# A transformer layer on one core: token-0 constants added by matmuls, and the turn of probabilities ahead of the scores

## The chip, the cores and the metric

The kernel runs on one core of one Trainium2 chip. The metric is device time of the whole program in microseconds (us); 640.14 us is the median of three runs of the kernel before (638.88 to 641.88).

## The reference

Eight sequences of 256 tokens with 192 features go through one layer: embedding, attention with two-dimensional relative positions, a feed-forward block. Cut to what matters here:

```python
h = tok(x)                                     # embedding and position, [8, 256, 192]
q, k, v = layernorm(h) @ qkv_w.T               # 12 heads of 64
r_p_k = tab_kv[iv] + tab_kh[ih]                # [256, 256, 64], row and column distance
attn = softmax((q @ k.T + einsum("qd,qkd->qk", q, r_p_k)) * 64 ** -0.5)
r_p_v = tab_vv[iv] + tab_vh[ih]
out = attn @ v + einsum("qk,qkd->qd", attn, r_p_v)
h = h + out @ proj_w.T + proj_b
h = h + gelu(layernorm(h) @ in_weight.T + in_bias) @ out_weight
```

`iv` and `ih` are the clipped distances of rows and of columns in a grid of 15 columns and 17 rows; token 0 has index 0 to and from every token. So key 0 has the constant vector `tab_kv[0] + tab_kh[0]` added for every query, and value 0 the constant `tab_vv[0] + tab_vh[0]`. These are the token-0 constants.

## The kernel before, in words

The engines are PE (TensorE), DVE (VectorE), ACT (ScalarE), POOL (GpSimd) and SP, which issues transfers. Each has a program of its own in one file (`build`, from line 177), and semaphores alone hold them together; an engine does its instructions in the order they stand in. There is no scheduler: the order is written out by `plan` (L44) and by the loops named `batch` on each engine.

Products that must be nearly exact in 32 bits are split: a value is a high part in the matmul's rounded type (`fp32r`) and a low part, its difference from the whole (`high_low`, L174). ACT makes the high part, DVE the low part, always in this order, out of the same PSUM bank.

A batch is one sequence. It has twelve steps, one for each head, and the steps go in pairs, since the scores of two heads are computed together. For heads s and s+1 (s even) the stations are:

- `scores` on PE (L1009): 16 matmuls into two banks.
- `maxima` on DVE (L846), one for each head, and `exps` on ACT (L682), two halves for each head, which leaves the probabilities P and their sums.
- `invert_sums` on DVE (L851), then `scale` on POOL (L518), which multiplies P by the inverted sums.
- `turn_p` on PE (L1026) (T for short): four transposes into one bank, `pt_bank`. It waits for POOL's product (`probs_scaled`) and for the low half of the head before (`pt_lo_ready`), which frees the bank.
- `move_pt` on ACT (L692) makes PT_hi, `low_pt` on DVE (L855) makes PT_lo.
- `values` on PE (L1036): six matmuls with V into `u_bank`. It waits for PT_lo of its head, and for OT and WT of the head before, which free that bank.
- `move_ot` on ACT (L699) copies WT (sums by relative position) and OT (the output), `move_wt` on DVE (L861) makes the low part of WT.

A head is turned two steps after its scores (`TURN`), and multiplied with V three steps after (`WEIGH`). Behind each step come tiles of other work that fill PE's time, listed by `plan`: of the next batch x (normalised input, turned), q, k, v and the relative keys a (by row) and b (by column); of the batch before the relative values c0, r1, c1 and the output projection o; of the batch itself r0. They share four banks in turn, so a tile is filled only when the tile four places earlier has been moved out (`fill`, L1070; `evacuate`, L564). The a and b tiles are carried by SP's transfers (`place_front`, L434) to `rel_whole`, and POOL's `place_rel` (L492) splits them for the next batch's scores.

The token-0 constants are added by DVE in the PSUM bank, before ACT may copy the tile: for k a column of each of two head pairs (L600), for v the first row (L623). ACT waits for that (`t0_added`, L595 and L617).

In an even step the three engines go through a pair in this order:

```python
scores(b, s // 2); turn_p(s - 2); values(s - 3); side(tl)        # PE
exps(b, s); move_pt(s - 2); exps(b, s + 1); move_ot(s - 3)       # ACT
maxima(b, s); maxima(b, s + 1); low_pt(s - 2); move_wt(s - 3)    # DVE
```

and in an odd step `turn_p(s - 2); values(s - 3); side(tl)` on PE, with the inversions of both heads on DVE. Batch 0 and batch 7 stand alone; batches 1 to 6 are three turns of a hardware loop of two batches. The feed-forward block follows.

Of the kernel before, what the change touches and what calls it, by code (L numbers as in the profile page):

```python
# [10 lines left out]
ALU = mybir.AluOpType  # L11
# [32 lines left out]
def plan(with_tail, with_front):  # L44
# [19 lines left out]
    front(5, ("a", 3), ("b", 0), ("b", 1))
    tail(6, ("c1", 0))
    front(6, ("b", 2), ("v", 1))
    tail(7, ("c1", 1), ("c1", 2))
    front(7, ("k", 1))
    tail(8, ("o", 0))
    tail(9, ("o", 1))  # L70
    put(9, ("r0", 0))
    put(10, ("r0", 1), ("r0", 2))
    front(10, ("v", 2))
    front(11, ("k", 2), ("v", 3))
    put(11, ("r0", 3))
# [101 lines left out]
def build(nc, tok, etab, pe, qkw, proj_w, proj_b, key_a, key_b, key_t0, val_rel, val_t0, key_hot, val_hot,  # L177
          ident_in, w1_in, b1_in, w2_in, out):
    with ExitStack() as ctx:
# [14 lines left out]
        unused = sb("unused", [128, 1])  # L194

# [27 lines left out]
        with ExitStack() as early:  # L223
# [11 lines left out]
            pe_sb = sb_early("pe_sb", [128, TC, D])  # L235
        raw = [raw_sb[:, c * CHUNK:c * CHUNK + CHUNK] for c in range(6)]
# [71 lines left out]
        t0_added = {kind: sem("t0_added_" + kind) for kind in ("k", "v")}  # L308
# [69 lines left out]
        last_c0, last_rel, last_out = last_tail[:3], last_tail[3:8], last_tail[8:]  # L378
# [25 lines left out]
        def _(sp):  # L404
# [7 lines left out]
            for e in range(2):  # L412
# [5 lines left out]
                sp.dma_start(key_t0_sb[r, :], key_t0).then_inc(ld_t0, 16)  # L418
            sp.dma_start(val_t0_sb[:], val_t0.rearrange("(o a) d -> o a d", o=1)).then_inc(ld_t0, 16)
# [52 lines left out]
        def _(pool):  # L472
# [38 lines left out]
            pool.wait_ge(low_set, 4)  # L511
# [52 lines left out]
        def evacuate(eng, on_act, b, kind, j, bk):  # L564
# [24 lines left out]
            if kind in ("q", "k"):  # L589
# [705 lines left out]
```

## Time and profile before

| what | value |
|---|---|
| median of three runs | 640.14 us |
| the profiled execution | 644.05 us |
| its span in the profile | 642.2 us |
| mean granted clock of TensorE | 0.891 |
| PE matmuls busy | 538.8 us, 84% |
| DVE busy | 382.8 us, 60% |
| ACT busy | 335.5 us, 52% |
| POOL busy | 184.1 us, 29% |

The profile is of one execution. Busy time of PE counts matmuls that are pipelined, so 84% does not say how much PE could still take. The granted clock is the share of TensorE's full clock that it was given in a stretch: 1.00 is 2.4 GHz, 0.50 is 1.2 GHz. A row of the timeline has the start in us from the span's start, the duration, the engine, the line of the program, the operation, what it writes and reads, and in brackets how long the engine had been idle and who ended that.

### The profile page before, as it was taken

How to read it: one execution, taken by the hardware profiler on the slowest of the kernel's cores; microseconds unless marked ns; L12 is line 12 of the kernel's file. 1: busy time of each engine (PE TensorE's matmuls, PEld its weight loads, DVE VectorE, ACT ScalarE, POOL GpSimd, SP SyncE). 2: the span in 40 equal slices, each digit the busy share in tenths (PEclk: the TensorE clock that was granted, in tenths of full speed). 3: DMA queues.
4: the chain of work that ended last, by engine and by line, in shares of the span. 5: the costliest groups of instructions: out<-in, count | busy, mean ns of one | idle time of the engine just before them, and what ended most of it. 6: DMA issues, size and time to landing. Idle time of an engine off the chain costs nothing.

```text
span 642.2 us, 12532 instructions
## 1 busy us (share of the span) xinstructions
PE 538.8 (84%) x4432; PEld 502.0 (78%) x4432; DVE 382.8 (60%) x941; ACT 335.5 (52%) x926; POOL 184.1 (29%) x177
## 2 busy tenths in 40 slices
PE   4777987898798869888888788977897779789997
PEld 4776877887698758877788677966897768679997
DVE  5744467665765566666665656667665766763221
ACT  4365765564546445663665546564654554634331
POOL 4607134222431341224221441225122534100000
PEclk9978977988897898899789969997978886779999
DMA  9441110020001100110002000300030200000001
GB/s 211 77 83 55 27 23 2 3 44 7 2 2 28 23 6 2 26 25 2 1 6 46 3 4 2 50 2 1 1 47 4 86 2 2 2 1 12 26 26 37
DMA packets 14177, 16.13 MB, mean 25 GB/s; under 512 B 7581, under 2 KB 11876, under 8 KB 13892
## 3 DMA queue, kind: packets, MB, share of 16 engines
q1 hardware_dynamic: 13962, 15.17, 11.8%
q8 instruction: 39, 0.64, 0.4%
q14 instruction: 32, 0.26, 0.1%
q10 hardware_dynamic: 144, 0.07, 0.0%
HBM read 7.36 MB, written 2.36 MB: 15 GB/s over the span
## 4 chain that ended last, share of the span: by engine, by line
PE 35%; DVE 26%; ACT 20%; issue 11%; SPq 4%; POOL 2%; DMA 1%; DVEq 1%; ACTq 1%; POOLq 0%
ACT P L687 9%; PE bank L1003 9%; DVE OT L653 8%; PE bank L1187 5%; PE bank L1127 5%; DVE negmax L848 4%; PE bank L1058 4%; ACT PT_hi L696 4%; PE bank L1022 3%; PE bank L1032 3%; DVE PT_lo L174 3%; PE bank L1045 2%; ACT WT L703 2%; DVE V_lo L174 2%; DVE WT L174 2%
## 5 line engine op out<-in xcount | busy, mean ns | idle before, releaser
L521 POOL TENSOR_TENSOR P<-P,rden 128x512 f32<-128x512 f32 x96 | 98.5, 1042 | 340.4 <-DVE rden L853 340.4
L687 ACT ACTIVATE P<-bank,negmax 128x256 f32<-128x256 f32 x192 | 89.6, 477 | 114.2 <-DVE negmax L848 114.2
L1032 PE MATMUL bank<-ident,P 128*128 128x128 f32 x384 | 68.5, 306 | 51.7 <-DVE PT_lo L174 48.1
L1032 PEld LDWEIGHTS bank<-ident,P 128*128 128x128 f32 x384 | 46.0, 152 | 66.1 <-issue 55.4
L174 DVE TENSOR_TENSOR PT_lo<-bank,PT_hi 128x512 fp32r<-128x512 f32 x96 | 65.6, 684 | 50.4 <-ACT PT_hi L696 49.4
L653 DVE TENSOR_TENSOR OT<-bank,OT 64x225 f32<-64x225 f32 (+2 forms) x224 | 84.5, 377 | 4.6 <-PE bank L1052 0.3
L848 DVE TENSOR_REDUCE negmax<-bank 128x2 f32<-128x512 f32 x96 | 61.6, 683 | 26.7 <-PE bank L1022 26.4
L1045 PE MATMUL bank<-PT_hi,V_hi 128*128 128x256 f32 x192 | 68.0, 354 | 10.0 <-ACT OT L705 7.6
L1058 PE MATMUL bank<-q_hi,key_hi 128*34 128x90 f32 (+3 forms) x272 | 62.4, 253 | 4.8 <-DVE k_lo L174 3.9
L1058 PE MATMUL bank<-q_lo,key_hi 128*34 128x90 f32 (+3 forms) x272 | 62.4, 253 | 0.0
L1003 PE MATMUL bank<-x_hi,wa_hi 128*128 128x256 f32 x192 | 59.1, 317 | 3.7 <-DVE x_lo L174 2.9
L1058 PE MATMUL bank<-q_hi,key_lo 128*34 128x90 f32 (+3 forms) x272 | 62.1, 253 | 0.0
L174 DVE TENSOR_TENSOR WT<-bank,WT 32x256 fp32r<-32x256 f32 x96 | 40.5, 422 | 33.6 <-ACT WT L703 31.7
L696 ACT ACTIVATE PT_hi<-bank 128x512 fp32r<-128x512 f32 x96 | 57.0, 593 | 4.7 <-PE bank L1032 4.3
L1047 PE MATMUL bank<-PT_lo,V_hi 128*128 128x256 f32 x192 | 59.2, 308 | 0.0
L1046 PE MATMUL bank<-PT_hi,V_lo 128*64 128x256 f32 x192 | 59.0, 307 | 0.0
L1052 PE MATMUL bank<-WT,val_sb 96*64 96x90 f32 (+1 forms) x528 | 56.8, 262 | 0.4
L1045 PEld LDWEIGHTS bank<-PT_hi,V_hi 128*128 128x128 f32 x192 | 41.3, 215 | 19.5 <-ACT OT L705 15.7
L1003 PE MATMUL bank<-x_hi,wa_lo 128*128 128x256 f32 x192 | 55.4, 299 | 0.0
L1052 PEld LDWEIGHTS bank<-WT,val_sb 96*64 96x64 f32 x528 | 52.3, 154 | 1.5 <-DVE OT L653 0.9
L1127 PE MATMUL bank<-pw_sb,OT 128*128 128x192 f32 x192 | 43.9, 393 | 2.3 <-DVE OT L653 2.3
L703 ACT ACTIVATE WT<-bank 64x256 fp32r<-64x256 f32 x96 | 36.7, 382 | 17.1 <-PE bank L1047 14.6
(101 smaller groups left out, 1300.2 us busy)
## 6 DMA issues: line engine op xcount, KB each, us to landing
rel_whole<-rel_stage SPq DMA_DIRECT2D x32, 96.0 KB, 3.4
rel_whole<-rel_stage SPq DMA_DIRECT2D x32, 90.0 KB, 2.9
out<-OT SPq DMA_DIRECT2D x8, 192.0 KB, 1.9
raw_sb<-in_qkw SPq DMA_DIRECT2D x3, 384.0 KB, 8.0
raw_sb<-in_qkw SPq DMA_DIRECT2D x6, 192.0 KB, 7.9
val_raw<-in_val_rel SPq DMA_DIRECT2D x3, 264.0 KB, 5.5
pw_sb<-in_proj_w SPq DMA_DIRECT2D x1, 576.0 KB, 4.2
rel_whole<-in_w SPq DMA_DIRECT2D x1, 576.0 KB, 4.5
```

Of the source, the lines that this page charges most:

```text
L174: return eng.tensor_tensor(low, whole, high.bitcast(F32), ALU.subtract)
L521: pool.tensor_tensor(P[h % 3][:], P[h % 3][:], rden[:, h % 4, :].unsqueeze(2).to_broadcast([128, TC, S]), ALU.mult).then_inc(probs_scaled, 1)
L653: ins = eng.tensor_tensor(dst, src, dst, ALU.add)
L687: ins = act.activation(P[h % 3][:, t, :], score_bank[h % 2][:, t * S:t * S + S], ACT.Exp, bias=negmax[:, h % 4, t:t + 1], accum_out=den[:, ...
L696: act.activation(PT_hi[h % 2][:], pt_bank[:, :].rearrange("p (k q) -> p k q", k=TC), ACT.Copy).then_inc(pt_hi_ready, 1)
L848: dve.tensor_reduce(negmax[:, h % 4, :], score_bank[h % 2][:, :].rearrange("p (t s) -> p t s", t=TC), AX.X, ALU.max, negate=True).then_inc ...
L1003: ins = mm(out_t, *((x, wt) if x_stays else (wt, x)), start=(n == 0), stop=(n == len(terms) - 1))
L1032: ins = pe_.transpose(pt_bank[:, k * S + t * 128:k * S + t * 128 + 128], P[h % 3][:, t, k * 128:k * 128 + 128], ident[:])
L1045: mm(U, V_hi[p][:, k, h, :], PT_hi[h % 2][:, k, :], start=(k == 0), stop=False)
L1052: return mm(out_t, val_sb[:, g * DH:g * DH + DH], sums, start=True, stop=True)
L1058: ins = mm(out_t, key[:, cols], queries(q[b.par]), start=(n == 0), stop=(n == len(terms) - 1))
L1127: ins = mm(G[:, 0:D], OT[p][:, r, j * 128:j * 128 + 128], pw_sb[:, r, :], start=(r == 0), stop=(r == PAIRS - 1))
```

## The change

Three things are done.

1. The token-0 constants are added by matmuls. Three constant tiles are made once: `key_t0` and `val_t0`, which hold the high part in one row and the low part in another, and `at_0`, which is one in these two rows at token 0. A k tile gets two matmuls more (128 weight columns, two moving columns), a v tile of the first 128 tokens one more (384 columns). DVE's additions in PSUM and ACT's waits for them are gone, and one small transfer loads what three did.
2. In an even step T comes ahead of the scores on PE, PT_hi ahead of the first exponential on ACT, and WT and OT ahead of the second; on DVE PT_lo comes ahead of the maxima.
3. `plan` lists the tiles in other steps.

```diff
     tail(0, ("c0", 0))
     front(0, ("x", 0))
...
-    front(3, ("a", 0), ("k", 0))
+    front(3, ("a", 0), ("a", 1), ("k", 0))
...
@@ project, on PE
-            def project(out_t, x_stays, xs, w, ws):
+            def project(out_t, x_stays, xs, w, ws, more=()):
...
                 for n, (x, wt) in enumerate(terms):
+                    if n == len(terms) - 1:
+                        for part, stays, moves in more:
+                            mm(part, stays, moves, start=False, stop=False)
                     ins = mm(out_t, *((x, wt) if x_stays else (wt, x)), start=(n == 0), stop=(n == len(terms) - 1))
@@ fill, on PE
+                        more = [(G[:, r * S:r * S + 2], key_t0[:], at_0[:, 0:2])] if kind == "k" else ()
+                        ins = project(G[:, r * S:r * S + S], False, slice(0, S), w_qkv, slice(n0, n0 + 128), more)
...
+                    more = [(G[:, 0:6 * DH], at_0[:], val_t0[:])] if t0 == 0 else ()
@@ evacuate, on ACT and DVE
-                    if kind == "k":
-                        eng.wait_ge(t0_added["k"], b.at(TILES["k"], j + 1))
...
-                if kind == "k":
-                    first = whole[:, :, 0]
-                    eng.tensor_scalar(first, first, key_t0s[:, 0:1], None, ALU.add).then_inc(t0_added["k"], 1)
...
-                    v0 = whole_v[0:1]
-                    eng.tensor_tensor(v0, v0, val_t0s[0:1, :].unsqueeze(1).to_broadcast([1, 6, DH]),
-                                      ALU.add).then_inc(t0_added["v"], 1)
@@ batch, on ACT
+                    behind(b, s, TURN, move_pt)
                     if s % 2 == 0:
                         exps(b, s)
-                    behind(b, s, TURN, move_pt)
+                    behind(b, s, WEIGH, move_ot)
                     if s % 2 == 0:
                         exps(b, s + 1)
-                    behind(b, s, WEIGH, move_ot)
@@ batch, on DVE
+                    if s % 2 == 1:
+                        invert_sums(b, s - 1)
+                    behind(b, s, TURN, low_pt)
                     if s % 2 == 0:
                         maxima(b, s)
                         maxima(b, s + 1)
                     else:
-                        invert_sums(b, s - 1)
-                    behind(b, s, TURN, low_pt)
-                    if s % 2 == 1:
                         invert_sums(b, s)
@@ batch, on PE
+                    behind(b, s, TURN, turn_p)
                     if s % 2 == 0:
                         scores(b, s // 2)
-                    behind(b, s, TURN, turn_p)
```

The tiles of a batch in the middle, step by step:

| step | before | after |
|---|---|---|
| 0, 1 | x, c0, c0; q, q | c0, x; c0, q, q |
| 2, 3 | q, c0, v; r1, a, k | c0, q; r1, a, a, k |
| 4, 5 | r1, r1, a, a; r1, a, b, b | r1, r1, a; r1, a, v, b |
| 6, 7 | c1, b, v; c1, c1, k | b; c1, b, k |
| 8, 9 | o; o, r0 | c1, c1, v; r0, o, r0 |
| 10, 11 | r0, r0, v; k, v, r0 | o, k; v, v, r0, r0 |

On PE, batch 0, heads 6 and 7: the second half of the scores (L1022, then L1028), the turn of head 4 (L1032, then L1038) and the first product with V of head 3 (L1045). Before:

```order
L1022 MATMUL bank<-k_hi,q_hi 128x256 x2
L1022 MATMUL bank<-k_hi,q_lo 128x256 x2
L1022 MATMUL bank<-k_lo,q_hi 128x256 x2
L1022 MATMUL bank<-key_hot_sb,rel 128x256 x2
L1032 MATMUL bank<-ident,P 128x128 x4
L1045 MATMUL bank<-PT_hi,V_hi 128x256
```

And now, from the last matmul of a b tile (L1064) to the first half of the scores:

```order
L1064 MATMUL bank<-q_hi,key_lo 30x17x6
L1038 MATMUL bank<-ident,P 128x128 x4
L1028 MATMUL bank<-k_hi,q_hi 128x256 x2
L1028 MATMUL bank<-k_hi,q_lo 128x256 x2
L1028 MATMUL bank<-k_lo,q_hi 128x256 x2
L1028 MATMUL bank<-key_hot_sb,rel 128x256 x2
```

The turn has moved from behind the scores to ahead of them; what it waits for now holds the scores too.

On ACT, batch 0, heads 8 and 9: exponentials (L687, then L678), PT_hi (L696, then L687), WT and OT, behind a copy of k. Before:

```order
L571 ACTIVATE k_hi<-bank 128x512
L687 ACTIVATE P,den<-bank,negmax 128x256 x2
L696 ACTIVATE PT_hi<-bank 128x512
L687 ACTIVATE P,den<-bank,negmax 128x256 x2
L703 ACTIVATE WT<-bank 64x256
L705 ACTIVATE OT<-bank 64x256
```

And now:

```order
L574 ACTIVATE k_hi<-bank 128x512
L687 ACTIVATE PT_hi<-bank 128x512
L678 ACTIVATE P,den<-bank,negmax 128x256 x2
L694 ACTIVATE WT<-bank 64x256
L696 ACTIVATE OT<-bank 64x256
L678 ACTIVATE P,den<-bank,negmax 128x256 x2
```

PT_hi no longer stands behind an exponential, and WT and OT stand behind one of the two.

On DVE, batch 0, steps 10 and 11: maxima (L848, then L842), PT_lo, the low part of WT, the inversions (L853, then L847), k_lo, V_lo. Before:

```order
L848 TENSOR_REDUCE negmax<-bank 128x2 x2
L174 TENSOR_TENSOR PT_lo<-bank,PT_hi 128x512
L174 TENSOR_TENSOR WT<-bank,WT 32x256
L653 TENSOR_TENSOR OT<-bank,OT 64x3x3x25 x4
L174 TENSOR_TENSOR V_lo<-bank,V_hi 128x384
L853 RECIPROCAL rden<-den 128x2
L174 TENSOR_TENSOR PT_lo<-bank,PT_hi 128x512
L853 RECIPROCAL rden<-den 128x2
L174 TENSOR_TENSOR WT<-bank,WT 32x256
L600 TENSOR_SCALAR bank<-bank,key_t0s 128x2
L174 TENSOR_TENSOR k_lo<-bank,k_hi 128x512
```

And now:

```order
L175 TENSOR_TENSOR PT_lo<-bank,PT_hi 128x512
L842 TENSOR_REDUCE negmax<-bank 128x2 x2
L175 TENSOR_TENSOR WT<-bank,WT 32x256
L175 TENSOR_TENSOR k_lo<-bank,k_hi 128x512
L847 RECIPROCAL rden<-den 128x2
L175 TENSOR_TENSOR PT_lo<-bank,PT_hi 128x512
L847 RECIPROCAL rden<-den 128x2
L175 TENSOR_TENSOR WT<-bank,WT 32x256
L175 TENSOR_TENSOR V_lo<-bank,V_hi 128x384 x2
```

PT_lo of the even head stands ahead of the maxima, the addition for k is gone, and less work of tiles stands ahead of the first inversion.

## Rows read from the trace of the kernel before

**Rows 1.** Waits, whole span: engine, line, releaser: total us, times, longest.
```profile
PE bank L1032 <- DVE PT_lo L174: 48.1, 32, 3.0
...
ACT k_hi L571 <- DVE bank L600: 46.1, 24, 3.9
```

**Rows 2.** Windows: length, PE, PEld, DVE, ACT, POOL busy, clock, DMA.
```profile
372.00:437.50 65.50, 57.24 (x499) 52.56 (x497) 42.97 (x103) 36.61 (x105) 18.03 (x18) 0.91 0.09 14
```

**Rows 3.** Waits of PE in two batches in the middle (303.6 to 437.5).
```profile
PE bank L1032 <- DVE PT_lo L174: 12.3, 8, 2.4
PE bank L1045 <- ACT OT L705: 2.3, 6, 0.4
PE bank L991 <- DVE hn L823: 2.3, 1, 2.3
PE bank L1022 <- DVE k_lo L174: 2.2, 1, 2.2
```

**Rows 4.** Timeline, heads 4 and 5 of such a batch.
```profile
328.33 1.28 DVE L848 TENSOR_REDUCE negmax<-bank 128x2 f32<-128x512 f32 x2
...
329.04 0.47 ACT L687 ACTIVATE P<-bank,negmax 128x256 f32<-128x256 f32 x1 [1.35 <-DVE negmax L848]
...
329.96 0.59 ACT L696 ACTIVATE PT_hi<-bank 128x512 fp32r<-128x512 f32 x1
...
330.59 0.69 DVE L174 TENSOR_TENSOR PT_lo<-bank,PT_hi 128x512 fp32r<-128x512 f32 x1 [0.98 <-ACT PT_hi L696]
...
331.42 0.63 PE L1032 MATMUL bank<-ident,P 128*128 128x128 f32 x4 [1.63 <-DVE PT_lo L174]
...
332.43 0.55 PE L1045 MATMUL bank<-PT_hi,V_hi 128*128 128x256 f32 x1 [0.38 <-ACT OT L705]
```

**Rows 5.** Windows of the same batch, by the granted clock (columns as above).
```profile
309.50:315.00 5.50, 5.37 (x24) 5.11 (x25) 4.30 (x11) 2.49 (x6) 2.09 (x3) 0.50 0.00 0
...
332.30:338.20 5.90, 5.77 (x53) 5.66 (x55) 3.44 (x13) 3.56 (x10) 2.05 (x2) 0.50 0.30 33
...
351.50:354.00 2.50, 0.13 (x2) 0.14 (x2) 1.27 (x2) 2.46 (x10) 0.00 (x0) 1.00 0.01 3
```

**Rows 6.** Timeline at full clock: scores, turn, V, maxima, c, b and V tiles.
```profile
315.48 0.39 PE L1022 MATMUL bank<-k_hi,q_hi 64*128 64x256 f32 x2
...
316.63 0.66 PE L1032 MATMUL bank<-ident,P 128*128 128x128 f32 x4
...
316.90 1.28 DVE L848 TENSOR_REDUCE negmax<-bank 128x2 f32<-128x512 f32 x2
...
317.04 0.36 PE L1045 MATMUL bank<-PT_hi,V_hi 128*128 128x256 f32 x1
...
317.83 0.28 PE L1003 MATMUL bank<-x_hi,wa_hi 128*128 128x256 f32 x1
...
340.75 0.65 PE L1052 MATMUL bank<-WT,val_sb 96*64 96x102 f32 x5
...
342.65 0.38 PE L1003 MATMUL bank<-wa_hi,x_hi 128*128 128x384 f32 x1
...
343.56 0.60 PE L1032 MATMUL bank<-ident,P 128*128 128x128 f32 x4
```

**Rows 7.** Timeline, the normalised input on DVE at the start of a batch.
```profile
303.64 1.75 DVE L823 TENSOR_SCALAR hn<-h_sb,mv,rstd 128x192 f32 x2
```

**Rows 8.** Timeline of the beginning: moments, deviation, first relative tile.
```profile
29.28 1.04 DVE L811 BATCH_NORM_AGGREGATE mv<-stats 128x2 f32<-128x6 f32 x14
...
32.57 0.29 ACT L673 ACTIVATE rstd<-mv,eps_sb 128x14 f32<-128x14 f32 x1
...
34.28 0.97 ACT L571 ACTIVATE rel_stage<-bank 34x450 f32<-34x450 f32 x2
```

**Rows 9.** Timeline, scores of heads 4 and 5, POOL's products of 2 and 3.
```profile
324.65 0.39 PE L1022 MATMUL bank<-k_hi,q_hi 64*128 64x256 f32 x2
...
324.86 2.04 POOL L521 TENSOR_TENSOR P<-P,rden 128x512 f32<-128x512 f32 x2 [8.95 <-DVE rden L853]
```

More of the change, by code:

```diff
@@ L52, in plan @@
     front = lambda s, *tiles: put(s, *tiles) if with_front else None
+    tail(0, ("c0", 0))
     front(0, ("x", 0))
-    tail(0, ("c0", 0), ("c0", 1))
+    tail(1, ("c0", 1))
     front(1, ("q", 0), ("q", 1))
+    tail(2, ("c0", 2))
     front(2, ("q", 2))
-    tail(2, ("c0", 2))
-    front(2, ("v", 0))
     tail(3, ("r1", 0))
-    front(3, ("a", 0), ("k", 0))
+    front(3, ("a", 0), ("a", 1), ("k", 0))
     tail(4, ("r1", 1), ("r1", 2))
-    front(4, ("a", 1), ("a", 2))
+    front(4, ("a", 2))
     tail(5, ("r1", 3))
[L64 to L70, printed above, removed]
-    put(9, ("r0", 0))
[L72 to L75, printed above, removed]
+    front(5, ("a", 3), ("v", 0), ("b", 0))
+    front(6, ("b", 1))
+    tail(7, ("c1", 0))
+    front(7, ("b", 2), ("k", 1))
+    tail(8, ("c1", 1), ("c1", 2))
+    front(8, ("v", 1))
+    put(9, ("r0", 0))
+    tail(9, ("o", 0))
+    put(9, ("r0", 1))
+    tail(10, ("o", 1))
+    front(10, ("k", 2))
+    front(11, ("v", 2), ("v", 3))
+    put(11, ("r0", 2), ("r0", 3))
     return steps
@@ L307, in build @@
         moved_hi = {kind: sem("moved_hi_" + kind) for kind in ("x", "q", "k", "v")}
-        t0_added = {kind: sem("t0_added_" + kind) for kind in ("k", "v")}
+        t0_cleared = sem("t0_cleared")
+        t0_high = sem("t0_high")
         front_dma = sem("front_dma")
@@ L789, in _ @@
             dve.memset(eps_sb[:], EPS).then_inc(eps_set, 1)
+            dve.memset(ones[:], 1.0).then_inc(low_set, 1)
+            for t in (key_t0, val_t0, at_0):
+                dve.memset(t[:].bitcast(F32), 0.0).then_inc(t0_cleared, 1)
             for r, low in ((0, 0.0), (REL, 1.0), (2 * REL, 0.0), (3 * REL, 1.0)):
@@ L898, in _ @@
                 if step == 1:
-                    dve.wait_ge(ld_t0, 16 * 3)
-                    dve.tensor_tensor(key_t0s[:], key_t0_sb[:, 0:1], key_t0_sb[:, 1:2], ALU.add).then_inc(t0_ready, 1)
-                    dve.tensor_tensor(val_t0s[:], val_t0_sb[:, 0, :], val_t0_sb[:, 1, :], ALU.add).then_inc(t0_ready, 1)
-                    dve.wait_ge(t0_ready, 2)
+                    dve.wait_ge(ld_t0, 16)
+                    dve.tensor_tensor(t0_sum[:], t0_sb[:, :, 0, :], t0_sb[:, :, 1, :], ALU.add).then_inc(t0_ready, 1)
+                    dve.wait_ge(t0_ready, 1)
+                    dve.wait_ge(t0_cleared, 3)
+                    each = (key_t0[:].rearrange("p (e d) -> p e d", d=DH), val_t0[:].rearrange("p (e d) -> p e d", d=DH))
+                    for n, t0 in enumerate(each):
+                        dve.tensor_copy(t0[0:1], t0_sum[:, n:n + 1, :].to_broadcast([1, t0.shape[1], DH])).then_inc(t0_high, 1)
+                    dve.tensor_copy(at_0[0:1, 0:1], ones[0:1, 0:1]).then_inc(t0_high, 1)
+                    dve.tensor_copy(at_0[REL:REL + 1, 0:1], ones[REL:REL + 1, 0:1]).then_inc(t0_high, 1)
+                    dve.wait_ge(t0_high, 4)
+                    for n, t0 in enumerate(each):
+                        high_low(dve, t0[REL:REL + 1], t0_sum[:, n:n + 1, :].to_broadcast([1, t0.shape[1], DH]),
+                                 t0[0:1]).then_inc(t0_ready, 1)
                 side(tl)
```

30 lines of the change are left out of this document (14 added, 16 removed).

## The prediction

> **What bounds the kernel now.** I read the list of waits first, since no engine fills the span. TensorE (PE) is stopped longest by one cause: a turn of probabilities that waits for the low half PT_lo of the head before it, 48.1 us in 32 waits [rows 1]. Then the windows by batch: a batch of about 66 us has PE busy 57.24 us at a mean granted clock of 0.91 [rows 2], so a batch loses time in two ways, by PE standing still and by PE running at half its clock. The waits of two batches in the middle split the standing still [rows 3]: 12.3 us PT_lo, 2.3 us OT, 2.3 us hn, 2.2 us at the seam of the loop. Per batch: 6.15, 1.15, 1.15, and 1.1 that stays.
>
> Why PT_lo is late shows in one pair of heads [rows 4]. For pair (4, 5) VectorE (DVE) starts the maxima at 328.33; the first exponential starts at 329.04 (+0.71); the copy PT_hi of head 2, turned long ago, is queued behind it on ScalarE (ACT) and starts at 329.96; PT_lo starts at 330.59; the turn of head 3 at 331.42, after 1.63 us of idle PE. From maxima to that turn it is 3.09 us, to the products with V of head 2 (they wait for OT too) at 332.43 it is 4.10 us.
>
> The clock is the second loss. It is 0.50, the lower level of 1.2 GHz, from 309.5 to 315.0 and from 332.3 to 338.2; the second spell begins right after that wait, while PE rested through 2.4 us from 351.5 with the clock at 1.00 and no fall behind it [rows 5]. So a wait makes a spell likely and not certain.
>
> **The parts of the change.**
>
> *Order within a pair.* I write T, S, V for turn, scores, products with V. PE now does S(s, s+1), T(s-2), V(s-3), tiles, then T(s-1), V(s-2), tiles. After the change T(s-2) stands ahead of S, PT_hi ahead of the first exponential, PT_lo ahead of the maxima. At full clock [rows 6] S takes 1.15 us (315.48 to 316.63), T 0.41, V 0.79, a V tile 0.91 (342.65 to 343.56). Old chain from the start of S: maxima at 316.90, which is +1.42, T(s-1) not before 1.42 + 3.09 = 4.5, V(s-2) not before 5.5. New chain from the start of T(s-2): PT_hi at 0.67, PT_lo at 1.3 to 2.0 (it takes 0.69 in [rows 4]), so T(s-1) is free at 2.1; maxima at 2.0, exponential 2.7 to 3.63, WT and OT (0.4 each) to 4.43, low WT to 4.5, V(s-2) not before 4.6. PE's own work ahead of V(s-2) is 0.41 + 1.15 + 0.79 + 0.41 = 2.8 us and the even step's tiles E. The wait left is 1.8 - E. The wait for PT_lo goes; late next is V(s-2), for OT and WT.
>
> *Waits left, pair by pair (a batch in the middle).* Steps 2, 4, 8, 10 hold tiles for more than 1.8 us, so no wait there. Step 6 keeps one tile, b1: a c tile (0.65) and a b tile took 1.90 together (340.75 to 342.65), so b1 is about 1.3 and the wait 0.5 us. In step 3 the first a tile needs q_lo of the third q tile; ACT copies that q tile behind both exponentials, at about 5.4 us of the pair, which makes q_lo ready at 6.75; PE is there near 5.9 and waits 0.9 us. Step 0 is the worst. DVE normalises hn there, 1.75 us [rows 7], and PE waited 2.3 for it [rows 3]. After the change DVE still ends the last tiles some 2.1 us behind PE, hn is ready at 3.85, x, now behind one c0 tile, waits 1.1; PT_lo (to 4.55) and the maxima (5.2) follow hn, then the exponential (6.2), WT and OT (7.0), so V(10), for which PE is ready at 5.1, waits 2.0; behind the second exponential and the x copies x_lo is ready at 9.6, and the first q tile, due at 8.4, waits 1.3. Sum: 0.5 + 0.9 + 1.1 + 2.0 + 1.3 = 5.8 us against 6.15 + 1.15 + 1.15 = 8.45 now. Gain 2.65 a batch.
>
> *Token-0 constants on PE.* Added per batch: six matmuls of 128 weight columns for k, two of 384 columns for V. The nearest rows [rows 6]: a turn is four of 128 weight columns in 0.41, 0.10 each; a V tile is five in 0.91, 0.18 each. So 0.6 + 0.36, about 0.95 us, all on PE; bounds nothing (inside a wait) and twice that (at half clock). Removed: the additions on DVE and ACT's waits for them, 46.1 us for k_hi [rows 1], all off PE's own chain in the middle, where k and V are needed steps later; I count nothing there, but it is what lets DVE reach PT_lo and the maxima in time.
>
> *The clock.* A spell costs up to half of its PE time, 2.7 to 2.9 us [rows 5], less what it hides of waits; I take 2.0. The spell behind the wait in pair (4, 5) should go, as the new order leaves no wait there; the one in step 0 and 1 should stay. One spell less: 2.0 us.
>
> *A batch in the middle:* 2.65 - 0.95 + 2.0 = 3.7, times six is 22. Bounds: about -1 (half the gain in waits, 1.3, no spell gone, the additions at half clock, 1.9) to +7.3 (both spells go, 1.7 + 2 x 2.8).
>
> *Beginning.* On ACT the copies of k, the deviation (32.57), the exponential's table and the first copy of rel_stage (34.28) are queued behind one another [rows 8], and the copies of k wait for DVE's additions [rows 1]. Without the additions ACT has the k tiles copied by then, and the square root comes right behind the aggregation, which starts at 29.28, takes 1.04 and itself moves 0.9 forward: at 29.5 in place of 32.57 [rows 8]. Everything up to the first placing follows: 3 us. The few new small operations on DVE there stand in for the two that loaded the constants; the transfers become one from three. I take both at nothing, between -1 and +1 (PE first needs the constants in the first k tile, microseconds later).
>
> *First and last batch.* In the last batch no front tiles fill the steps, so the chain governs each of six pairs: 5.5 - 4.6 = 0.9, less c tiles that move to odd steps; 0.75 x 6 = 4.5. In batch 0 tiles move from even to odd steps while T waits for the first products; 1.5, between 0 and 4.5.
>
> *Order on GpSimd (POOL).* Its products are needed by T, which is now ahead of S. In the pair above the first product, begun at 324.86, ended near 325.9, while S had begun at 324.65 [rows 9]: it would have held S. By the chain above each first product is 0.75 to 2.2 us early after the change, since DVE's side work ahead of its reciprocal shrinks. I take nothing, with 1.25 us a pair as the other end (a rival). SP's placing transfers start when the a and b tiles are moved, the last of them one step later, and are used three steps on: nothing.
>
> *Sum:* 22 + 3 + 4.5 + 1.5 = 31 us. The profiled execution took 644.05 us, 1.85 more than its span; 613 is left. It lies 3.9 above the median of the runs, 640.14, so 609 as a median.
>
> **Rivals.**
>
> *The clock stays up.* If both spells of a batch go, a batch gains up to 7.3 us: 44 + 9 = 53, 587 us. For it: far fewer waits in the middle pairs. Against it: over 4 us of waits stay in steps 0 and 1. The Trainium skill, page "TensorE: Matmul & The Clock Gate", section "Part 1: The HAM clock gate", says that the throttled state is the default and that sustained activity releases it; read strictly, a batch without long rests would run at 2.4 GHz throughout and 587 would be the time. The trace agrees in part: the rest from 351.5 was followed by no fall, the shorter one before 331.42 was [rows 4, 5]. Chance 0.13.
>
> *The wait only moves.* PE rests as long at V(s-2) and at the tiles as it did at T(s-1), and the spells stay: the batches give nothing, and 3 us of the beginning with some 4 at the ends leave 633. For it: V(s-2) hangs on the same ACT queue, and the old order already shows 2.3 us of such waits [rows 3]. Chance 0.17.
>
> *Scores shut in behind POOL (slower).* T holds S until POOL's product is there. It decides where DVE's reciprocal comes over a microsecond later than I reckon. At the 1.25 us seen, in six pairs of six batches: 45 us against the gain of 31: 640 - 31 + 45 = 654. Against it: each pair's reciprocals then have less ahead of them. Chance 0.10.
>
> *It doesn't do what it says.* T(s-2) itself waits for PT_lo(s-3), so put first it may stand where T(s-1) stood, and S with it: no change, 640. In the chain that PT_lo is done over a microsecond before. Chance 0.08.
>
> **Numbers.** The forecast has 0.52, with 609 us. Faster by over 0.5% (about what a measurement of this kernel can tell from no change, 3.2 us) takes forecast, full clock and moved wait: 0.82; same 0.08; slower 0.10. The range reaches from 587, the full clock, to 636, which takes in the moved wait and the bound of -1 a batch (640 + 6 - 9 = 637).
>
> **What would show it.** Right: PE's wait for PT_lo falls from 48 us to under 10; waits for OT, WT, x_lo and hn grow to about 4 us in steps 0 and 1 of a batch; a batch takes 62 to 63 us in place of 66; one spell of half clock each instead of two or three; rel_stage is first written near 31. Wrong: PE waiting for POOL ahead of a turn in most pairs, or ACT's wait for the maxima moving one to one into a wait of V; a batch still at 66 us.

## The result, and the profile after

The changed kernel takes 606.55 us (median of 4 runs, 605.73 to 607.83) against 641.01 (638.88 to 642.8) for the kernel before beside it: a ratio of 0.9465, 95% interval 0.9429 to 0.9502, so 34 us faster. 609.0 was forecast, in a range of 587 to 636. The profiled execution took 607.01 us, its span 605.2, at a mean granted clock of 0.932 (before 644.05, 642.2 and 0.891). Medians, here and below, are of all executions; the ratios leave out those that fell into a slower state (four of the eleven of e1, one of the six of e11).

The waits of TensorE (PE) in the changed kernel, whole span: total us, times, longest. They answer to [rows 1].

```profile
PE bank L1051 <- ACT OT L696: 17.8, 24, 1.9
PE bank L1038 <- POOL P L524: 9.9, 5, 5.4
PE bank L1009 <- DVE x_lo L175: 7.9, 8, 2.0
...
PE bank L994 <- DVE hn L817: 6.1, 6, 2.0
PE bank L1064 <- DVE q_lo L601: 5.8, 7, 0.9
PE bank L1137 <- DVE OT L644: 5.8, 8, 2.3
PE bank L1038 <- DVE PT_lo L175: 4.7, 4, 2.2
...
PE bank L1009 <- DVE val_t L175: 3.7, 1, 3.7
```

The 48.1 us for PT_lo are 4.7 now. In their place stand shorter waits for OT and for the tiles' inputs (x_lo, q_lo, hn). POOL ahead of a turn has grown, to 9.9 us in five waits, 5.4 at the longest (before 3.0 in three, 1.2 at the longest), and val_t, one of the new constants, is new.

Windows, columns as in [rows 2]: the same two batches in the middle, first of the kernel before (from the scores of one batch to those of the second next), then of the changed kernel, with its two spells of half clock, which answer to [rows 5].

```profile
300.67:434.56 133.89, 113.91 (x986) 105.01 (x984) 86.72 (x207) 73.22 (x210) 40.11 (x39) 0.90 0.09 14
```

```profile
293.00:300.00 7.00, 5.80 (x29) 5.69 (x29) 4.54 (x12) 4.12 (x12) 3.00 (x3) 0.51 0.01 2
357.00:365.00 8.00, 6.77 (x40) 6.26 (x40) 4.54 (x11) 3.58 (x8) 3.00 (x3) 0.57 0.01 3
...
287.12:410.44 123.32, 110.71 (x1001) 103.21 (x1000) 82.67 (x197) 75.06 (x210) 40.20 (x39) 0.94 0.10 15
```

Two batches take 10.6 us less. PE is busy 3.2 us less although it has more matmuls, since it runs at half clock for less of the time (mean granted clock 0.94 in place of 0.90); by the waits of these windows it stands 12.5 us in place of 19.4 (after: OT 4.6, the seam of the loop 2.1, x_lo 1.8, q_lo 1.6, hn 1.2, the o tiles 1.0, other 0.2).

By the first matmul of the scores of each batch the difference of the spans splits like this:

| stretch | before, us | after, us | gain | forecast |
|---|---|---|---|---|
| start to the first scores | 49.77 | 53.09 | -3.3 | +3 |
| batch 0 | 49.2 | 52.25 | -3.0 | +1.5 |
| batches 1 to 6 | 403.0 | 365.1 | +37.9 | +22 |
| batch 7 and the rest | 140.2 | 134.7 | +5.5 | +4.5 |
| sum | 642.2 | 605.2 | +37.0 | +31 |

The sum came out near; two of its four terms have the wrong sign, and the largest is off by 16 us. So the time alone doesn't say that the reasons were right. The first row is uncertain by about a microsecond: in six other runs with the changed beginning (e1, e2, e4, e7, e11, e12) the first scores came between 51.92 and 53.35 us, in three with the old one (e3, e5, e9) between 49.12 and 49.40.

### The profile page after: what moved, and what is told of

Same layout as the page of the kernel before. It is cut to its first block, busy times and chain, and to the rows that moved or that the text cites. A ratio compares the mean times of both kernels' runs of the same rounds, so it can differ in the third digit from the quotient of the medians.

```text
span 605.2 us, 12643 instructions
## 1 busy us (share of the span) xinstructions
PE 524.3 (87%) x4496; PEld 491.4 (81%) x4496; DVE 372.4 (62%) x910; ACT 342.5 (57%) x926; POOL 185.0 (31%) x177
## 3 DMA queue, kind: packets, MB, share of 16 engines
q1 hardware_dynamic: 13802, 15.17, 12.8%
## 4 chain that ended last, share of the span: by engine, by line
PE 46%; DVE 18%; ACT 17%; issue 11%; SPq 4%; POOL 2%; DMA 1%; DVEq 0%; ACTq 0%; POOLq 0%
PE bank L1009 18%; ACT P L678 7%; PE bank L1064 6%; PE bank L1137 6%; PE bank L1197 5%; DVE negmax L842 5%; DVE OT L644 4%; PE bank L1028 3%; DVE PT_lo L175 3%; ACT WT L694 3%; PE bank L1038 2%; PE bank L1051 2%; ACT k_hi L574 2%; PE bank L1058 1%; SPq L445 1%
## 5 line engine op out<-in xcount | busy, mean ns | idle before, releaser
L678 ACT ACTIVATE P<-bank,negmax 128x256 f32<-128x256 f32 x192 | 89.3, 470 | 90.4 <-DVE negmax L842 89.2
L1051 PE MATMUL bank<-PT_hi,V_hi 128*128 128x256 f32 x192 | 64.3, 335 | 19.6 <-ACT OT L696 17.8
L1038 PE MATMUL bank<-ident,P 128*128 128x128 f32 x384 | 62.1, 286 | 19.1 <-POOL P L524 9.9
L687 ACT ACTIVATE PT_hi<-bank 128x512 fp32r<-128x512 f32 x96 | 57.2, 596 | 36.5 <-PE bank L1038 36.0
L1064 PE MATMUL bank<-q_hi,key_hi 128*34 128x90 f32 (+3 forms) x272 | 61.2, 250 | 5.8 <-DVE q_lo L601 5.8
L842 DVE TENSOR_REDUCE negmax<-bank 128x2 f32<-128x512 f32 x96 | 61.6, 682 | 5.5 <-PE bank L1028 5.2
L1051 PEld LDWEIGHTS bank<-PT_hi,V_hi 128*128 128x128 f32 x192 | 37.5, 195 | 32.8 <-ACT OT L696 23.1
L1038 PEld LDWEIGHTS bank<-ident,P 128*128 128x128 f32 x384 | 45.5, 148 | 22.2 <-POOL P L524 13.1
L1064 PE MATMUL bank<-q_lo,key_hi 128*34 128x90 f32 (+3 forms) x272 | 61.5, 252 | 0.0
L1064 PE MATMUL bank<-q_hi,key_lo 128*34 128x90 f32 (+3 forms) x272 | 61.0, 251 | 0.0
L1053 PE MATMUL bank<-PT_lo,V_hi 128*128 128x256 f32 x192 | 55.3, 288 | 0.0
L1052 PE MATMUL bank<-PT_hi,V_lo 128*64 128x256 f32 x192 | 55.2, 288 | 0.0
L1058 PEld LDWEIGHTS bank<-WT,val_sb 96*64 96x64 f32 x528 | 50.8, 149 | 1.4 <-DVE OT L644 0.9
L1009 PEld LDWEIGHTS bank<-x_hi,wa_hi 128*128 128x128 f32 x192 | 40.4, 210 | 13.3 <-issue 13.3
L1009 PE MATMUL bank<-x_lo,wa_hi 128*128 128x256 f32 x144 | 43.8, 304 | 0.0
```

The lines of the kernel that those rows point to most:

```text
L678: ins = act.activation(P[h % 3][:, t, :], score_bank[h % 2][:, t * S:t * S + S], ACT.Exp, bias=negmax[:, h % 4, t:t + 1], accum_out=den[:, ...
L687: act.activation(PT_hi[h % 2][:], pt_bank[:, :].rearrange("p (k q) -> p k q", k=TC), ACT.Copy).then_inc(pt_hi_ready, 1)
L842: dve.tensor_reduce(negmax[:, h % 4, :], score_bank[h % 2][:, :].rearrange("p (t s) -> p t s", t=TC), AX.X, ALU.max, negate=True).then_inc ...
L1009: ins = mm(out_t, *((x, wt) if x_stays else (wt, x)), start=(n == 0), stop=(n == len(terms) - 1))
L1038: ins = pe_.transpose(pt_bank[:, k * S + t * 128:k * S + t * 128 + 128], P[h % 3][:, t, k * 128:k * 128 + 128], ident[:])
L1051: mm(U, V_hi[p][:, k, h, :], PT_hi[h % 2][:, k, :], start=(k == 0), stop=False)
```

## The experiments

All ratios are to the kernel before, run beside them on the same chip (its median was 640.7 to 643.2 us).

| kernel | median, us | ratio, 95% interval |
|---|---|---|
| the change | 606.55 | 0.9465 [0.9429, 0.9502] |
| e1 scores first on PE | 645.8 | 1.0037 [0.9992, 1.0081] |
| e2 constants alone | 604.6 | 0.9431 [0.9396, 0.9466] |
| e3 order and new table, without the constants | 612.3 | 0.9545 [0.9506, 0.9584] |
| e4 the change with the old table | 593.1 | 0.9251 [0.9219, 0.9284] |
| e5 order alone, old table | 618.5 | 0.9636 [0.9610, 0.9663] |
| e6 constants prepared early | 602.35 | 0.9386 [0.9357, 0.9414] |
| e7 POOL's order in batch 0 | 603.5 | 0.9403 [0.9373, 0.9433] |
| e9 k_lo behind the maxima, else as before | 612.3 | 0.9569 [0.9542, 0.9596] |
| e11 old tail half of the table | 602.1 | 0.932 [0.9263, 0.9377] |
| e12 old front half of the table | 599.0 | 0.931 [0.9265, 0.9355] |
| e10 the version they point to | 582.5 | 0.9063 [0.9015, 0.9111] |

**The parts of the change, taken apart.** Four kernels, e1 to e4.

e1, in the changed kernel, on PE:

```diff
-                    behind(b, s, TURN, turn_p)
                     if s % 2 == 0:
                         scores(b, s // 2)
+                    behind(b, s, TURN, turn_p)
```

> The changed kernel, but TensorE does the scores of a pair ahead of the turn again; ScalarE, VectorE, the table and the constants stay as changed. Theory A (TensorE's order carries the gain in the middle): the maxima now stand on VectorE behind a low half whose turn begins 1.15 us later, so the products with V come 1.15 us later in every pair whose tiles don't cover it; with about three such pairs in each of eight batches 28 us come back and the time is 620 to 637 us, with more half-clock time than the 82 us of the changed kernel. Theory B (the copy PT_hi ahead of the exponentials and the constants carry it, the turn may stand on either side): 603 to 611 us. Rival in batch 0: TensorE's 5.4 us wait for GpSimd ahead of the second pair's scores goes, 3 us at most, whichever theory holds.

Measured 645.8 us: all of the gain is gone, more than theory A gave. PE's and ACT's waits in it:

```profile
PE bank L1051 <- ACT OT L696: 45.2, 33, 1.8
...
ACT PT_hi L687 <- PE bank L1038: 93.5, 49, 5.7
```

PE waits 45.2 us for OT ahead of the products with V, against 17.8 in the changed kernel, and ACT 93.5 us for the turn ahead of the copy PT_hi, against 36.0. That copy is first on ACT now, and PT_lo first on VectorE (DVE), so exponentials and maxima stand behind a turn that the old place on PE makes late. The three engines' orders belong together. The long wait ahead of the second pair's scores in batch 0 did go (from the first pair's scores to the second's it is 3.92 us in place of 7.7), but the second pair then took 13.88 in place of 10.04: nothing was won there.

e2, in the kernel before: PE's additions and DVE's preparation, as in the change; the order on PE, ACT and DVE and the table untouched.

```diff
-                    eng.tensor_scalar(first, first, key_t0s[:, 0:1], None, ALU.add).then_inc(t0_added["k"], 1)
...
+                        more = [(G[:, r * S:r * S + 2], key_t0[:], at_0[:, 0:2])] if kind == "k" else ()
...
```

> The kernel before with the token-0 constants added by TensorE, and nothing else: old order on all engines, old table. Theory A (the order carries the gain; the constants cost TensorE 0.95 us a batch and 3 us at the beginning): 640 to 652 us, and TensorE's wait for PT_lo stays above 40 us. Theory B (ScalarE's 46 us of waiting for VectorE's additions was the cause of late exponentials and copies): 612 to 628 us, the wait for PT_lo below 30 us.

Measured 604.6: theory B's side, and below its range; its reason, ACT's 46 us, is answered by e9 below. The part that I had counted as a cost on PE and at nothing on the other engines gives as much alone as the whole change.

e3, in the kernel before: the new order on three engines and the new table, the constants as before.

```diff
+                    behind(b, s, TURN, turn_p)
                     if s % 2 == 0:
                         scores(b, s // 2)
-                    behind(b, s, TURN, turn_p)
...
```

> The kernel before with the new order on TensorE, ScalarE and VectorE and the new table, but the token-0 constants added by VectorE as before. Theory A (the order carries the gain and the constants cost): 600 to 612 us, and the first scores come at 50 us as before, not at 53. Theory B (the constants are needed for it): ScalarE's wait for the additions stays near 46 us and holds the exponentials behind it; 622 to 640 us. My prediction called the constants that which lets VectorE reach the low half in time, which would lie between, 612 to 622 us.

Measured 612.3: at the edge between theory A and the value in between. The first scores come at 49.40 us, as in the kernel before. So the order with its table, too, gives most of the gain without the constants.

e4, in the changed kernel: the old table.

```diff
-    tail(0, ("c0", 0))
     front(0, ("x", 0))
-    tail(1, ("c0", 1))
+    tail(0, ("c0", 0), ("c0", 1))
...
```

> The changed kernel with the old table of tiles by step. Theory A (order within a pair): 604 to 616 us. Theory C (the table, which brings tiles to the steps where a pair has no other cover): 620 to 640 us, with longer waits for OT or WT where the new table has put tiles, in steps 6 and 7 above all.

Measured 593.1, 13.5 us below the change and below theory A's range: the new table costs time. The waits in steps 6 and 7 that theory C asked for are not there.

**Why the constants give so much.** In the kernel before, the stretch of [rows 4] once more, with what stands ahead of the maxima. DVE, then ACT:

```profile
323.04 0.55 DVE L623 TENSOR_TENSOR bank<-bank,val_t0s 1x384 f32<-1x384 f32 x1
324.15 0.56 DVE L174 TENSOR_TENSOR V_lo<-bank,V_hi 128x384 fp32r<-128x384 f32 x1 [0.56 <-ACT V_hi L571]
...
325.93 0.78 DVE L653 TENSOR_TENSOR OT<-bank,OT 64x225 f32<-64x225 f32 x2
326.75 0.23 DVE L600 TENSOR_SCALAR bank<-bank,key_t0s 128x2 f32<-128x2 f32 x1
327.72 0.69 DVE L174 TENSOR_TENSOR k_lo<-bank,k_hi 128x512 fp32r<-128x512 f32 x1 [0.75 <-ACT k_hi L571]
...
327.09 0.60 ACT L571 ACTIVATE k_hi<-bank 128x512 fp32r<-128x512 f32 x1 [1.23 <-DVE bank L600]
```

PE began this pair's scores at 324.65 [rows 9] and was through at 325.86, but the maxima begin at 328.33 [rows 4]. DVE comes to a k tile behind its other work, adds the constant, stands 0.75 us until ACT has copied k_hi (ACT waited 1.23 for the addition), subtracts, and only then reaches the maxima. It is two engines handing one tile back and forth, with the critical instruction queued behind it. A V tile did the same to DVE just before: 0.55 us for the addition at 323.04, then 0.56 until ACT had copied V_hi. The same pair with the constants alone (e2), DVE, then ACT and PE:

```profile
306.25 0.56 DVE L174 TENSOR_TENSOR V_lo<-bank,V_hi 128x384 fp32r<-128x384 f32 x1
...
308.03 0.78 DVE L643 TENSOR_TENSOR OT<-bank,OT 64x225 f32<-64x225 f32 x2
308.89 0.69 DVE L174 TENSOR_TENSOR k_lo<-bank,k_hi 128x512 fp32r<-128x512 f32 x1
309.50 1.28 DVE L841 TENSOR_REDUCE negmax<-bank 128x2 f32<-128x512 f32 x2
311.75 0.69 DVE L174 TENSOR_TENSOR PT_lo<-bank,PT_hi 128x512 fp32r<-128x512 f32 x1 [0.97 <-ACT PT_hi L686]
...
308.19 0.60 ACT L573 ACTIVATE k_hi<-bank 128x512 fp32r<-128x512 f32 x1 [0.83 <-PE bank L1008]
...
312.86 0.51 PE L1037 MATMUL bank<-ident,P 128*128 128x128 f32 x3
```

ACT copies k_hi as soon as PE has filled the tile, DVE doesn't stand, the maxima start 1.42 us after the scores' start at 308.08, and the turn at 312.86 has no wait. From the scores' start to the maxima it was 3.68 us before, 2.26 more. Of these, 0.93 were gained back ahead of k_lo (the addition of 0.23 and the stand of 0.75) and 1.10 ahead of V_lo (0.55 and 0.56); the rest, 0.2, is that PE's k tile is that much longer in e2, so that its scores start later. Here the copy PT_hi still stands behind an exponential, as in [rows 4]: that alone doesn't make PT_lo late.

The pair is no special case. In a batch of the kernel before, PE waited for PT_lo in the pairs that begin with heads 0, 4, 8 and 10, for 1.3, 1.6, 2.4 and 0.8 us; the pairs 4 and 8 follow the k tiles of steps 3 and 7. In the same batch of e2 the waits of pairs 4 and 8 are gone and those of 0 and 10 stay, 1.3 and 0.8; over the whole span 19.7 us of the 48.1 are left.

e9 tries this without the constants on PE and without the new order. In the kernel before, the addition stays; only k_lo goes behind the maxima of the next pair:

```diff
                     eng.tensor_scalar(first, first, key_t0s[:, 0:1], None, ALU.add).then_inc(t0_added["k"], 1)
+                    if later:
+                        return
...
                         maxima(b, s + 1)
+                        if s > 0:
+                            for tb, kind, j, bk, _ in steps[s - 1]:
+                                if kind == "k":
+                                    low_k(tb, j, bk)
...
```

> The kernel before with one edit on VectorE: where a k tile falls in an odd step, VectorE still adds the constant there, but writes k_lo behind the maxima of the next pair, so that it no longer stands for ScalarE's copy k_hi ahead of them. Same additions, same order, same table. Theory F (the low half PT_lo was late because the maxima were: VectorE waited in k_lo for ScalarE, which waited for VectorE's addition): 612 to 628 us, the wait of TensorE for PT_lo below 35 us. Rival (the work of the additions, or those for V, or the place of the copy PT_hi): 634 to 645 us, the wait above 42 us.

Measured 612.3, theory F. Waits of e9, ACT's and PE's:

```profile
ACT k_hi L571 <- DVE bank L600: 45.4, 24, 3.9
...
PE bank L1047 <- DVE PT_lo L174: 18.8, 20, 1.8
PE bank L1067 <- DVE k_lo L174: 7.8, 7, 1.9
```

The same pair in it, PE, then DVE:

```profile
306.31 0.39 PE L1037 MATMUL bank<-k_hi,q_hi 64*128 64x256 f32 x2
...
308.65 1.29 DVE L850 TENSOR_REDUCE negmax<-bank 128x2 f32<-128x512 f32 x2
```

ACT waits for the additions as long as before, 45.4 us against 46.1 [rows 1], and yet 28 us are gone: that large row costs little. What cost was that DVE stood behind it with the maxima queued there: they now start 2.34 us after the scores' start, in place of 3.68, with the stand of 0.75 and k_lo (0.69) out of their way. e9 moves both at once; that the stand counts and not k_lo's own work is seen in e2, where k_lo still precedes the maxima. The additions for V are left in e9, and its late k_lo costs PE waits of its own, 7.8 us. How the 8 us or so between e9 and e2 divide among these and ACT's wait was not measured.

**Two cures of one wait.** e5 is the fourth corner: in the kernel before the order alone, with the old table (the three engines' hunks of the change, nothing else).

```diff
-                    if s % 2 == 0:
-                        exps(b, s)
                     behind(b, s, TURN, move_pt)
+                    if s % 2 == 0:
+                        exps(b, s)
...
```

> The kernel before with the new order on TensorE, ScalarE and VectorE alone: old table, additions by VectorE. The constants alone took 37 us off, order and constants with the old table 48, order and new table without the constants 29. Theory D (two cures of one wait: each alone takes most of it, together little more; the new table costs 13 us as it did with the constants): 594 to 606 us. Theory E (without the constants the order needs the new table, since it spreads the tiles with additions): 612 to 630 us.

Measured 618.5, inside theory E's range. PE's waits in it, and one turn ahead of the scores of heads 4 and 5:

```profile
PE bank L1045 <- ACT OT L705: 25.1, 24, 1.8
PE bank L1032 <- POOL P L521: 20.5, 16, 5.3
...
PE bank L1032 <- DVE PT_lo L174: 2.4, 4, 1.0
...
318.12 0.65 PE L1032 MATMUL bank<-ident,P 128*128 128x128 f32 x4 [1.20 <-POOL P L521]
```

The order alone ends the wait for PT_lo, too. What DVE's additions hold up is now paid for elsewhere: PE waits 25.1 us for OT and 20.5 for POOL's products, against 14.9 and 12.8 in e4, the same order and table without the additions. In each of the six middle batches one turn stands some 1.2 us for POOL with the scores behind it: the prediction's rival, at its price, in one pair of a batch. In e4 such a turn stands 0.3 us at most in these batches.

With the old table the order takes 22 us off without the constants and 11.5 more with them; the constants take 37 off with the old order and 25 with the new. They overlap, since both shorten the wait for PT_lo, but not wholly: 37 and 22 would be 59, and together they give 48. The new table gives 6 us without the constants and costs 13.5 with them: so it helps around the additions and hurts where they are gone.

e11 and e12 split the table: in the changed kernel only the tail tiles (c0, r1, c1, o and r0), or only the front tiles (x, q, k, a, b, v), go back to their old steps.

```diff
-    tail(0, ("c0", 0))
-    tail(1, ("c0", 1))
+    tail(0, ("c0", 0), ("c0", 1))
...
```

> The changed kernel with half of the old table: the tiles of the batch before and of the batch itself (c0, r1, c1, o, r0) where they stood before, those of the next batch (x, q, k, a, b, v) where the change puts them. The whole old table took 13.5 us off. Theory G (the c0 tile taken out of step 0 leaves TensorE uncovered there: the waits in steps 0 and 1 are 3.6 us in the changed kernel and 2.7 with the old table, and those at the o tiles 0.5 against 0; the half-clock spell of 8 us begins there): 594 to 599 us. Rival H (the tiles of the next batch: a tile a of step 3 that waits 0.8 us for q_lo, the later V tiles, and 2.6 us in batch 0, which has no tail): 603 to 607 us.

```diff
-    front(3, ("a", 0), ("a", 1), ("k", 0))
-    front(4, ("a", 2))
+    front(3, ("a", 0), ("k", 0))
+    front(4, ("a", 1), ("a", 2))
...
```

> The other half: x, q, k, a, b, v where they stood before, c0, r1, c1, o, r0 where the change puts them. Theory G: 602 to 606 us. Rival H: 593 to 598 us. If neither half gives more than 4 us while both together gave 13.5, the cost is in how the two halves fall together in single steps.

Both ratios are 0.93, between the change and e4: by them the halves give 9 and 10 us of the 13.5, each uncertain by some 4 (the runs of e11 spread from 594 to 603), and neither G nor H holds alone. In the waits of two batches (windows as above) the old table of e4 saves 1.8 us of 12.5, and PE's busy time falls by 2.2 at a clock of 0.96 in place of 0.94; that is 2 us a batch, and 2.6 more lie in batch 0. Whether the two halves add up can't be told within that uncertainty, and which of the moved tiles costs the time stays open.

**The beginning.** DVE in the changed kernel while it prepares the constants, then POOL beside it:

```profile
18.02 0.97 DVE L894 TENSOR_TENSOR t_sum<-t_sb 1x128 f32<-1x128 f32 x1 [1.61 <-DMA t_sb<-in_t]
19.02 1.88 DVE L899 CAST key_t<-t_sum 1x128 fp32r<-1x128 f32 x1
20.83 0.34 DVE L899 CAST val_t<-t_sum 1x384 fp32r<-1x384 f32 x1
...
21.44 2.22 DVE L175 TENSOR_TENSOR key_t<-t_sum,key_t 1x128 fp32r<-1x128 f32 x1
...
24.16 1.29 DVE L601 SCALAR_TENSOR_TENSOR q_lo<-bank,q_hi 128x512 fp32r<-128x512 f32 x2
...
18.99 1.84 POOL L175 TENSOR_TENSOR wb_lo<-raw_sb,wb_hi 128x768 fp32r<-128x768 f32 x1
20.91 2.61 POOL L175 TENSOR_TENSOR key_lo<-key_raw,key_hi 128x1092 fp32r<-128x1092 f32 x1
```

The preparation lasts from 18.02 to 24.1 us, and q_lo and PE's first k tile (3.7 us for val_t) wait for it. Two operations on one partition take 1.88 and 2.22 us; each ends within 0.15 us of POOL's operation beside it (20.83, 23.52). The kernel before had shown this already:

```profile
19.56 1.62 DVE L900 TENSOR_TENSOR key_t0s<-key_t_sb 128x1 f32<-128x1 f32 x1 [2.81 <-DMA val_t_sb<-in_val_t]
```

POOL's operation beside it ended at 21.16, this one at 21.18. e6 moves transfer and preparation ahead of POOL's work:

```diff
             act.dma_start(ident[:], ident_in).then_inc(ld_emb, 16)
+            act.dma_start(t0_sb[:], t0_in.rearrange("(o t) a d -> o t a d", o=1)).then_inc(ld_t0, 16)
...
```

> The changed kernel with one edit at the beginning: the transfer of the token-0 constants is issued on ScalarE's queue behind the identity, and VectorE prepares them ahead of the one-hot compares, before GpSimd begins its splits. Theory A (the 5.7 us that the preparation took at 18 to 24 us, stretched beside GpSimd's splits, delay all that follows): first scores at 48 to 50 us in place of 53, the whole 601 to 603.5 us, and each of the small operations under 0.7 us. Rival (the weight splits of GpSimd hold k and the key tables anyway): first scores at 52 to 53 us, 605 to 607 us.

Measured 602.35, theory A; the first scores at 48.88 in place of 53.09. The same two operations in e6:

```profile
6.16 0.21 DVE L795 CAST key_t<-t_sum 1x128 fp32r<-1x128 f32 x1
...
6.91 0.28 DVE L175 TENSOR_TENSOR key_t<-t_sum,key_t 1x128 fp32r<-1x128 f32 x1
```

0.21 and 0.28 us: the operations are the same and POOL is idle (from 1.9 to 9.05).

**Batch 0.** PE and POOL in the changed kernel, where the turn of head 0 now stands ahead of the second pair's scores:

```profile
59.75 1.12 PE L1038 MATMUL bank<-ident,P 128*128 128x128 f32 x4 [5.42 <-POOL P L524]
60.79 0.58 PE L1028 MATMUL bank<-k_hi,q_hi 64*128 64x256 f32 x2
...
55.24 1.04 POOL L501 TENSOR_TENSOR rel<-rel_whole,in_low 128x512 fp32r<-128x512 f32 x1
56.36 1.26 POOL L175 TENSOR_TENSOR rel<-rel_whole,rel 128x512 fp32r<-128x512 f32 x1
57.70 0.99 POOL L510 TENSOR_TENSOR h_sb<-h_sb,pb_sb 128x384 f32<-128x384 f32 x1
58.65 2.04 POOL L524 TENSOR_TENSOR P<-P,rden 128x512 f32<-128x512 f32 x2
```

The product of head 0 (58.65) waits behind the third placing, which the fifth pair needs first, and the bias. e7 turns that round:

```diff
-            for j in range(THIRDS):
+            for j in range(THIRDS - 1):
                 place_rel(Batch(0), j)
...
-            add_bias(Batch(0))
...
                     scale(b, h)
+                    if h == 1 and b.i is None and b.k == 0:
+                        place_rel(b, THIRDS - 1)
...
+                        add_bias(b)
...
```

> The changed kernel with one edit in batch 0 on GpSimd: the third placing and the bias of batch 0 behind the first two products of probabilities, which they preceded. Theory A (GpSimd's queue is what held the turn of head 0 and with it the second pair's scores for 5.4 us): the second pair's scores come 2 to 3 us sooner, the whole 603.5 to 605 us. Rival (that time is idle anyway because the third pair waits later for the placings, or a wait for the transfers takes its place): 606 to 608 us.

Measured 603.5, theory A. In e7 that turn and those scores are:

```profile
56.77 1.12 PE L1040 MATMUL bank<-ident,P 128*128 128x128 f32 x4 [3.09 <-POOL P L521]
57.82 0.58 PE L1030 MATMUL bank<-k_hi,q_hi 64*128 64x256 f32 x2
```

From the first scores to the second pair's it is 5.90 us in place of 7.71, and batch 0 takes 49.9 in place of 52.25.

**Put together.** e10 has the change's order and constants, the old table, e7's order on POOL, and the constants early, but behind four of the eight one-hot compares:

```diff
+            compare(range(4))
             dve.wait_ge(ld_t0, 16)
...
                     embed(c)
+                if step == 0:
+                    compare(range(4, B))
```

> The version that the runs point to: the order and the constants as changed, the old table, GpSimd's third placing and bias behind the first two products, and the constants prepared early, here behind four of the eight one-hot compares (ahead of all of them they held the first embedding back by 2 us), the other four behind the embeddings of batch 3. By the single edits 593.1 - 3 - 4.2 = 586 us; 584 with the 2 us of the compares; 580 to 588 us. Rival (in batch 0 the two edits at the beginning run into the same wait, that for the placing transfers): 588 to 591 us.

Measured 582.5, as forecast from the single edits, and 24 us below the change. Windows of two batches and PE's longest waits in it:

```profile
270.48:388.53 118.05, 108.18 (x1002) 101.46 (x1002) 83.11 (x198) 74.26 (x210) 40.33 (x39) 0.96 0.10 15
```

```profile
PE bank L1056 <- ACT OT L697: 15.1, 22, 1.5
PE bank L1014 <- DVE x_lo L174: 12.9, 8, 2.0
PE bank L1043 <- POOL P L519: 11.1, 9, 3.1
```

The first scores come at 46.95 us. What is left is OT, the start of a batch (hn, x_lo), and POOL's products ahead of a turn, the latter nearly all in batches 0 and 7 (0.3 us in the two batches of the window).

## Why the prediction was right or wrong

- **What bounds the kernel** (PE, by the wait for PT_lo and by the clock): right. The wait is 4.7 us in place of 48.1, as "under 10" asked, and the mean clock rose with it.
- **Why PT_lo is late** ("the copy PT_hi of head 2, turned long ago, is queued behind it"): half right, and the step that failed first. The place of the copy is one of two conditions: with the order alone the wait is 2.4 us (e5). But in e2 the copy stands behind the exponential as before and the waits of pairs 4 and 8 are gone. The row that I read from, 328.33 for the maxima, was itself 3.68 us behind the scores' start, while my own old chain had 1.42 for it [rows 6]. I didn't ask what held it; the additions did, and DVE's stands for ACT behind them (e2, and for k e9).
- **Token-0 constants** ("the additions on DVE and ACT's waits for them ... all off PE's own chain in the middle"; "I count nothing there"): wrong, and it is the largest miss. The constants give 37 us alone, 25 beside the order with the old table, and 5 to 6 beside the order with the new one (e3 against the change). ACT's 46.1 us were indeed off the chain or nearly so (e9 keeps them and gains 28 us), but DVE's additions and stands were on it. The clause that followed, that this "is what lets DVE reach PT_lo and the maxima in time", named the mechanism and gave it no price. The price of the added matmuls was right: the k tile of step 3 takes 1.55 us from its first matmul to the scores in e2 (306.53 to 308.08), before 1.33 (323.32 to 324.65), so 0.22 for each of three k tiles, and 0.18 for each of two V tiles, 1.0 a batch for the 0.95 taken.
- **Order within a pair, and the waits left**: the chain was right, its part of the gain was not. In the second of the two batches PE waits 0.45 for hn, 1.92 for OT, 1.23 for x_lo and 0.82 for q_lo; forecast were 1.1, 2.0, 1.3 and 0.9. But with the constants in place the order gives 11.5 us with the old table, and with the table that comes with it nothing that can be told from e2's time.
- **The table**: never priced against the old one. I worked out what waits it leaves, not what the old steps would have left under the new order; 13.5 us lay there (e4).
- **The clock**: one spell a batch instead of two or three, in steps 0 and 1, as forecast. PE's busy time fell by 1.6 us a batch with 1.0 us of matmuls added, so some 2.6 us from the clock; 2.0 was taken. The waits fell by 3.45 a batch in those two, 2.65 forecast.
- **Beginning** ("three from ... I take both at nothing, between -1 and +1"; rel_stage near 31): wrong. rel_stage is first written at 36.62 us, against 34.28 [rows 8]. ACT's copies of k no longer wait for additions, but for PE, which stood 3.7 us for the constants; the preparation taken at nothing cost about 4 us (e6). With it out of the way the rest came out in part: in e6 the square root starts at 30.48 in place of 32.57 and rel_stage is written at 32.21, 2 of the 3 us; the aggregation did not move forward by 0.9 (29.41 against 29.28), and the first scores come 0.9 us earlier than before, not 3.
- **POOL** ("I take nothing", scores shut in as a rival): right in the middle batches of the change, where no such wait stands in the two batches of the windows, and it hangs on the additions: with them kept, and the old table, it stands there in each (1.2 us, e5). Wrong in batch 0, where the rival's mechanism came true, for 5.4 us at the longest, by the placings and the bias ahead of the product and not by a late reciprocal.
- **Rivals**: the wait did not only move, and the clock did not stay up all through. With 3.2 and 3.6 us of waits left at the start of the two batches shown above, a half-clock stretch stands there in each. The Trainium skill, page "TensorE: Matmul & The Clock Gate", section "Part 1: The HAM clock gate", says that activity releases the throttle; I had set that beside the full-clock rival. It made no better time than the rows did: 587 us read strictly, 609 from the rows, 606.55 measured.

So the time was right by luck, by errors of opposite sign: 16 us too little forecast for the middle, 11 too much for the beginning and batch 0. In the sums, the lower bound of a batch, 1.3 - 1.9, is -0.6 and not -1; the forecast doesn't hang on it.

## What to carry to other kernels

When a wait ends at an instruction that was itself late, follow that instruction back on its own engine's queue before naming a cause: here the long row (ACT, 46 us) was nearly harmless, and some 2 us of additions and short stands on DVE ahead of the maxima were what delayed them in the pair shown. An element-wise fix-up between two engines' evacuations of one tile makes each stand for the other; folded into the accumulation it cost PE about 0.2 us a tile here. And when several parts change together, run each with the old state of the others: two parts that cure the same wait don't add up, and one part can cost without being seen.

## What the runs showed of the hardware

Small DVE operations on SBUF beside a POOL operation took 1.88 and 2.22 us, and 0.21 and 0.28 with POOL idle; they ended with POOL's. The Trainium skill, page "SBUF — State Buffer", section "Who interferes with whom", says that a DVE instruction with two SBUF inputs contends with a POOL instruction that reads SBUF, that a cast can contend as well, and that whichever issues first has the shared ports for its whole instruction. The trace agrees; the cast of val_t at 20.83, begun in the gap between two POOL operations, took 0.34, as it did in e6. I had not applied it to the new preparation.

How the clock answers a rest was not the same each time: the two spells of the changed kernel above lie at the start of a batch, where PE had just waited 1.8 and 1.9 us for OT, while in the kernel before a rest of 2.4 us had no fall behind it [rows 5].
